# Four engines, four orders: how the attention chain and the third layer's chain are merged in the loop of a fused four-layer kernel

## The chip, the cores and the metric

One core of one Trainium2 chip. The engines are PE (TensorE), ACT (ScalarE), DVE (VectorE), POOL (GpSimd) and SP (SyncE, which issues DMAs). Each works through its own list of instructions in order; they meet by semaphores only. The metric is the device time of one execution, in microseconds (us).

## What is computed

Sixteen sequences of 128 tokens by 256 channels go through four layers, one after the other.

```python
x = L0(x, ctx, mask)   # 32 query heads on 8 key heads, softmax, projection, residual, layer norm
x = L1(x, ctx, mask)   # 16 heads over channels: softmax(q k), mean and std of v by it, then
                       # instance_norm(x) * std + mean
x = L2(x, ctx, mask)   # 16 heads, keys and values from layernorm(ctx): x + tanh(gate) * out
x = L3(x, ctx)         # RWKV-like: token shift, five mixes, r k v g w, and per head a state
                       # s = k v + w * s over the 128 tokens, out = r (u k v + s); group norm,
                       # gate, projection, residual; then a gated feed-forward with token shift
```

## The kernel before, in words

The sequences are taken in eight pairs. For one pair, the first three layers are the "attention chain", written as a Python generator of 46 steps on each engine (A0 to A45, a step ends at a `yield`); the fourth layer is the "third layer's chain" (layers are numbered from 0), 25 steps (L0 to L24). A step of the same number on two engines is the same place in the chain; on many engines a step holds no work. All are issued into five instruction streams by the function `turns`, once for each of PE, ACT, POOL and DVE: first attention for pair 0 alone, then a hardware loop of seven rounds (`Fori`, lines 257 to 261), in which attention of pair j and the third layer of pair j - 1 are merged by the string `ORDER` (line 85), and at the end the third layer of the last pair alone. One string serves all four engines. Within an engine nothing overtakes: a step that waits for a semaphore holds all that stands behind it in its engine's stream.

What lies in the steps, with the lines of the helpers by which the profile names them:

- A0: transposes of C and X (L355), copies CXT; POOL splits the mask. A1: projections of q and kv (L348, L350), ACT's copies QN and KN. A2: transposes (L361), KT copied by ACT (L760), QT by DVE (L1181).
- A3, A4: scores with mask, queries out (L460 or L462 mask passes, L468), DVE's maxima (L1156). A5: the maxima split (L1162 to L1168), transposed, QT copied. A6 to A13: scores with keys out, exponentials (L781, ACT), products (L474); in A10 DVE copies the first sequence's products, PE turns them back (L423), DVE normalises.
- A14 to A17: keys and values of layer 1 (L497), output projections, layer norm, queries of layer 1 (L512); POOL's rsqrt (L1008) in A14 and A16. A18: transposes L361, KT, QT. A19 to A22: 16 maxima (scores L527). A23: split (L1173), transposes, QT.
- A24 to A31: two units a step: scores (L536), exponentials, products (L544); in A28 DVE copies products and takes moments (L1307 to L1317). A32: turn back, mean and std, X2 (L1333 to L1339). A33: X2 transposed (L355), kv of layer 2. A34: queries. A35: transposes. A36, A37: maxima. A38: split. A39 to A42: exponentials, products (L598). A43 to A45: turn back, projection, X3 (L1368).
- L0: statistics of X3, copy X3L (L1405). L1: norm (L1390), transposes (L637), affine (L919, ACT), shift SX (L1398), XM (L1414). L2: projection of XM, tanh (L926). L3, L4, L5: the five mixes (L644), T5 (L1423, DVE), X5 (L1072, POOL); in L5 also the first decay matmul and its tanh (L932). L6: second decay matmul (L674), EW, WS, k. L7: v. L8: v turned (L688), r, g.
- L9 to L12: for two of eight d each: PE spreads v (L703), DVE multiplies (L1448) and scans (L1451); POOL multiplies by r (L1082) in its steps L10 to L13. L13: PE sums over heads (L713). L14: ACT copies the sums (T in the profile), PE turns them (L721, L725), DVE makes ATT and DD (L1462 to L1469). L15: gates (L1474 to L1479), squares on ACT (L964). L16: variance (L1483), root (L967). L17: Y on DVE (L1486 to L1490), Y turned (L637), copied (VT). L18: projection with Wo (L348, VT). L19: X4 (L1494) and statistics. L20: norm, transposes, affine. L21: shift and XKR (L1503). L22: the feed-forward's fk and fr (L348, T and W), relu, square, tanh (L978 to L982). L23: fv (L348, RR), OUT (L1508, L1511). L24: waits for the end.

The attention chain uses PSUM banks 0 to 5, the third layer's chain banks 6 and 7.

```python
        def turns(eng, attention, layer3):
            for _ in attention(0, True):
                pass
            eng.wait_ge(w3_in, 16 * N_WEIGHTS3)
            with eng.Fori(1, NPAIR) as j:
                a, b = attention(j, False), layer3(j - 1, False)
                for step in ORDER:
                    next(a if step == "A" else b)
```

Of the kernel before, what the change touches and what calls it, by code (L numbers as in the profile page):

```python
# [43 lines left out]
for _name, _n in (("q0", 256), ("kv0", 128), ("o0", 256), ("kv2", 512), ("q2", 256), ("o2", 256),  # L44
# [21 lines left out]
    dve=15, pool=6,  # L66
# [15 lines left out]

ORDER = "LALALALLALALALLAALALAAAALALAAALALAALAALALAALALAAALAAALALAALAALAAAAAAAAA"


def build(nc, x, ctx_in, mask0, mask1, mask2, wall, w1, maaw2, decw2, rows, bcast, cols, gate,
          ident, ident_h, ident_b, gsel, srep, out):
    with ExitStack() as ctx:  # L90
# [158 lines left out]
        def b16(bank):  # L249
            return PB[:, bank, :].bitcast(BF16)  # L250

        def turns(eng, attention, layer3):

            for _ in attention(0, True):
                pass
            eng.wait_ge(w3_in, 16 * N_WEIGHTS3)
            with eng.Fori(1, NPAIR) as j:
                a, b = attention(j, False), layer3(j - 1, False)
                for step in ORDER:
                    next(a if step == "A" else b)  # L260
                assert next(a, None) is None and next(b, None) is None
            for _ in layer3(NPAIR - 1, False):
                pass
# [69 lines left out]
        def _(pe):  # L333
# [283 lines left out]
            def layer3(j, first):  # L617
# [133 lines left out]
                pe.wait_ge(sem["l3_done"], at(j, "l3_done"))  # L751
                yield

            turns(pe, attention, layer3)


        @block.scalar
        def _(act):
# [154 lines left out]
            def layer3(j, first):  # L913
# [73 lines left out]
                act.wait_ge(sem["act3"], at(j, "act3", 3))  # L987
                yield

            turns(act, attention, layer3)  # L990


        @block.gpsimd
        def _(pool):
# [64 lines left out]
            def layer3(j, first):  # L1059
# [35 lines left out]
                yield  # L1095
                yield

            turns(pool, attention, layer3)


        @block.vector
        def _(dve):
# [410 lines left out]
                yield  # L1513
                yield

            turns(dve, attention, layer3)


# [43 lines left out]
```

## Time and profile before

| what | before |
|---|---|
| time, median of 3 (lowest to highest) | 1698.42 us (1691.76 to 1701.35) |
| the profiled execution | 1702.76 us, its span 1700.9 us |
| busy: PE, DVE, ACT, POOL | 1260.0, 879.4, 592.6, 245.5 us |
| mean granted TensorE clock | 0.802 of full speed |

A row of the timeline gives start, duration, engine, line, operation, what is written from what, the shape, how many of the same were merged (x4), and in brackets the idle time of the engine before it and what ended that. A granted clock of 1.00 is 2.4 GHz, 0.50 is 1.2 GHz.

### The profile page before, as it was taken

The page shows a single profiled execution, that of the slowest core. Times are in us where ns is not written, and L with a number is a line of the kernel's source. Part 1 is how long each engine was busy: PE and PEld are TensorE (multiplying, and loading weights), DVE is VectorE, ACT ScalarE, POOL GpSimd, SP SyncE. Part 2 cuts the span into 40 slices and gives each one's busy share as a digit, 9 for nine tenths or more (in the row PEclk, how much of TensorE's full clock was granted, in tenths as well). Part 3 has the DMA queues.
Part 4 walks back from the last instruction along what each step waited for, and adds up shares of the span by engine and source line. Part 5 has one row for each costly group of instructions (what it writes and reads, how often), then busy time and mean ns, then how long its engine had stood idle before and what let it go on. Part 6 is the DMA issues. An engine that isn't in the chain of part 4 may idle for free. (4 is left out here: it accounts for less than half of the span.)

```text
span 1700.9 us, 23531 instructions
## 1 busy us (share of the span) xinstructions
PE 1260.0 (74%) x9139; PEld 708.8 (42%) x9139; DVE 879.4 (52%) x1576; ACT 592.6 (35%) x874; POOL 245.5 (14%) x380
## 2 busy tenths in 40 slices
PE   4865896678957699576985779756896668957674
PEld 2423543255423554235542444424543255423433
DVE  6353458435573346723476435753458335682353
ACT  1335232442315423154323533335232442316311
POOL 0020213002120012200140011300213002120030
PEclk9958797678957789577995979867897688967766
DMA  4000000000000000000000000000000000000000
GB/s 155 1 15 1 4 1 8 8 8 5 1 8 7 9 4 1 15 1 12 1 9 7 7 5 1 8 7 7 6 1 9 7 8 2 2 1 1 7 0 7
DMA packets 16919, 15.47 MB, mean 9 GB/s; under 512 B 6068, under 2 KB 15764, under 8 KB 16535
## 3 DMA queue, kind: packets, MB, share of 16 engines
q1 hardware_dynamic: 16790, 13.69, 2.7%
q8 instruction: 90, 1.47, 0.4%
q14 instruction: 39, 0.31, 0.1%
HBM read 11.59 MB, written 2.10 MB: 8 GB/s over the span
## 5 line engine op out<-in xcount | busy, mean ns | idle before, releaser
L1156 DVE TENSOR_REDUCE NM<-PB 128x4 f32<-128x1024 f32 (+1 forms) x224 | 262.1, 1218 | 58.3 <-PE PB L468 50.9
L781 ACT ACTIVATE PROB<-PB 128x1024 f32<-128x1024 f32 x224 | 218.0, 1028 | 139.5 <-PE PB L468 93.0
L527 PE MATMUL PB<-KT,QT 25*128 25x256 f16 x512 | 72.7, 386 | 96.8 <-DVE NM L1156 87.0
L1062 POOL TENSOR_TENSOR RSTD<-VE,NHALF 128x2 f32<-128x2 f32 x16 | 12.0, 750 | 815.7 <-DVE VE L1385 815.7
L1082 POOL TENSOR_TENSOR A<-A,RR 128x512 f32<-128x512 f32 x64 | 82.2, 1288 | 293.7 <-DVE A L1451 293.7
L1451 DVE TENSOR_TENSOR_SCAN A<-WS,A 128x512 f32<-128x512 f32 x64 | 103.2, 1613 | 2.2
L462 PE MATMUL PB<-MP,IDB 128*128 128x512 bf16 x384 | 102.3, 406 | 1.2 <-ACT KT L760 1.2
L544 PE MATMUL PB<-PROB,V 128*32 128x256 f32 x1024 | 93.4, 498 | 11.1 <-DVE EX L1310 9.9
L460 PE MATMUL PB<-IDB,MP 128*128 128x512 bf16 x384 | 95.3, 385 | 1.1 <-ACT QT L760 1.1
L361 PE MATMUL PB<-IDH,QN 128*128 128x128 f16 x768 | 76.1, 268 | 26.4 <-DVE QN L1175 20.9
L536 PE MATMUL PB<-QT,KT 27*128 27x256 f16 x512 | 49.7, 330 | 55.7 <-ACT PROB L781 45.0
L760 ACT ACTIVATE QT<-PB 128x1024 f16<-128x1024 f16 x48 | 46.5, 1021 | 116.0 <-PE PB L361 116.0
L361 PEld LDWEIGHTS PB<-IDH,QN 128*128 128x128 f16 x768 | 65.0, 125 | 37.9 <-DVE QN L1175 23.4
L527 PEld LDWEIGHTS PB<-KT,QT 25*128 25x128 f16 x512 | 17.6, 104 | 150.3 <-DVE NM L1156 138.4
L1448 DVE TENSOR_TENSOR A<-PB,KS 128x508 f32<-128x508 f32 x64 | 42.4, 663 | 65.2 <-PE PB L703 65.1
L703 PE MATMUL PB<-VT,SREP 128*128 128x512 f32 x128 | 68.9, 651 | 4.4 <-DVE A L1448 3.9
L1072 POOL TENSOR_TENSOR A<-T,XNT 128x512 f32<-128x512 f32 x40 | 46.2, 1179 | 150.5 <-DVE T L1423 150.4
L760 ACT ACTIVATE QN<-PB 128x512 f16<-128x512 f32 x48 | 28.8, 601 | 109.3 <-PE PB L513 66.2
L760 ACT ACTIVATE KT<-PB 128x1024 f16<-128x1024 f16 x48 | 48.4, 1023 | 50.4 <-PE PB L361 49.9
L1192 DVE RECIPROCAL RS<-PB 128x32 f32<-128x32 f32 (+1 forms) x32 | 9.6, 301 | 102.3 <-PE PB L423 101.9
L348 PE MATMUL PB<-A,W 128*128 128x256 f32 (+1 forms) x224 | 58.4, 404 | 0.0
L423 PE MATMUL PB<-ID,OTT 128*128 128x128 f32 x320 | 46.3, 287 | 13.4 <-ACT OTT L760 9.2
(231 smaller groups left out, 2230.1 us busy)
## 6 DMA issues: line engine op xcount, KB each, us to landing
W<-in_wall SPq DMA_DIRECT2D x1, 2272.0 KB, 10.3
X<-in_x SPq DMA_DIRECT2D x8, 256.0 KB, 2.7
C<-in_ctx_in SPq DMA_DIRECT2D x8, 256.0 KB, 2.7
out_x<-OUT SPq DMA_DIRECT2D x8, 256.0 KB, 2.2
M<-in_mask SPq DMA_DIRECT2D x8, 128.0 KB, 2.1
W<-in_wall SPq DMA_DIRECT2D x1, 1024.0 KB, 7.6
W<-in_wall SPq DMA_DIRECT2D x1, 640.0 KB, 6.9
MXR<-in_mask SPq DMA_DIRECT2D x8, 64.0 KB, 2.9
```

What stands on the lines that cost most here:

```text
L348: last = mm(dst, lhs[c], weights[c], start=(c == 0), stop=(c == n - 1 and bias is None))
L361: last = pe.transpose(h16(bank)[:, P * k:P * k + P], src[:, P * k:P * k + P], IDH[:, :])
L460: mm(PB[:, bank + b, :], MP[:, n, c, :], IDB[:, None, :].broadcast_to([P, 4, P]), start=(n == 0), stop=False)
L462: mm(PB[:, bank + b, :], IDB[:, :], MP[:, n, c:c + 1, :].broadcast_to([P, 4, P]), start=(n == 0), stop=False)
L527: last = mm(PB[:, bank + b, D * k:D * k + D], QT[rows_, c, 4 * a + tt, :], KT[rows_, c, tt:8:4, :], start=True, stop=True)
L544: last = mm(PB[32 * jj:32 * jj + 32, 4 + tt // 2, D * (tt % 2):D * (tt % 2) + D], V1[:, c, H1 * half + 4 * tt + jj, :], PROB[:, slot + jj, ...
L703: mm(PB[:, 6 + d % 2, :], SREP[:, d, :], flat(VT3[:, :, :, :]), start=True, stop=True).then_inc(sem["vd3"], 1)
L760: return act.activation(o, a, ACT.Copy, scale=scale)
L781: act.activation(PROB[:, slot:slot + 2, :], PB[:, bank:bank + 2, :], ACT.Exp).then_inc(sem["exp_done"], 1)
L1082: tt(A3[:, d], A3[:, d], RR[:, :, :, :], ALU.mult).then_inc(sem["pr3"], 1)
L1156: dve.tensor_reduce(dst, PB[:, bank:bank + 2, :].rearrange("p b (h s) -> p b h s", s=width), X_AXIS, ALU.max, negate=True).then_inc(sem["m ...
L1451: dve.tensor_tensor_scan(A3[:, d].rearrange("p c b t -> p (c b t)"), WS[:, :, :, :].rearrange("p c b t -> p (c b t)"), A3[:, d].rearrange( ...
```

## The change

`ORDER` becomes four strings, one for PE, ACT, POOL and DVE, each with 46 As and 25 Ls, and `turns` takes the string of its engine. No step's contents change, and no semaphore.

```diff
-ORDER = "LALALALLALALALLAALALAAAALALAAALALAALAALALAALALAAALAAALALAALAALAAAAAAAAA"
+ORDER = {
+    "pe": "ALALLALALALLLLALAALAAALLAAAAAALAALAALALAAALAALAALALAALAAALALAAAAAAAAALA",
+    "act": "ALLALLALALLLALLLAALAAAAAAAALAAALLAAAAALLAAAAALLAALAALLAAALLAAALAAAAAAAA",
+    "pool": "LALLLALAAALLAALLLLLAALALALAAAAAAAAALALALAAAALLLAALAAAAAALLAAAALAAAAAAAA",
+    "dve": "LALALALALALAALLLLLAAAAALALALAAAAALALAAAALAAALAAALALALALALAALAAAAAAAAAAL",
+}
-        def turns(eng, attention, layer3):
+        def turns(eng, order, attention, layer3):
-                for step in ORDER:
+                for step in order:
-            turns(pe, attention, layer3)
+            turns(pe, ORDER["pe"], attention, layer3)
```

(and the same for act, pool and dve). Written out, with the steps numbered:

```
before  L0 A0 L1 A1 L2 A2 L3 L4 A3 L5 A4 L6 A5 L7 L8 A6 A7 L9 A8 L10 A9..A12 L11 A13 L12 A14..A16 L13 A17 L14
        A18 A19 L15 A20 A21 L16 A22 L17 A23 A24 L18 A25 L19 A26..A28 L20 A29..A31 L21 A32 L22 A33 A34 L23 A35
        A36 L24 A37..A45
PE      A0 L0 A1 L1 L2 A2 L3 A3 L4 A4 L5 L6 L7 L8 A5 L9 A6 A7 L10 A8..A10 L11 L12 A11..A16 L13 A17 A18 L14
        A19 A20 L15 A21 L16 A22..A24 L17 A25 A26 L18 A27 A28 L19 A29 L20 A30 A31 L21 A32..A34 L22 A35 L23
        A36..A44 L24 A45
ACT     A0 L0 L1 A1 L2 L3 A2 L4 A3 L5 L6 L7 A4 L8 L9 L10 A5 A6 L11 A7..A14 L12 A15..A17 L13 L14 A18..A22
        L15 L16 A23..A27 L17 L18 A28 A29 L19 A30 A31 L20 L21 A32..A34 L22 L23 A35..A37 L24 A38..A45
POOL    L0 A0 L1 L2 L3 A1 L4 A2..A4 L5 L6 A5 A6 L7 L8 L9 L10 L11 A7 A8 L12 A9 L13 A10 L14 A11..A19 L15 A20
        L16 A21 L17 A22..A25 L18 L19 L20 A26 A27 L21 A28..A33 L22 L23 A34..A37 L24 A38..A45
DVE     L0 A0 L1 A1 L2 A2 L3 A3 L4 A4 L5 A5 A6 L6..L10 A7..A11 L11 A12 L12 A13 L13 A14..A18 L14 A19 L15
        A20..A23 L16 A24..A26 L17 A27..A29 L18 A30 L19 A31 L20 A32 L21 A33 L22 A34 A35 L23 A36..A45 L24
```

## Rows read from the trace of the kernel before

**Rows 1.** The page, busy us of each engine, share of the span, instructions

```profile
PE 1260.0 (74%) x9139; PEld 708.8 (42%) x9139; DVE 879.4 (52%) x1576; ACT 592.6 (35%) x874; POOL 245.5 (14%) x380
```

**Rows 2.** One line's instructions: duration ns min/median/max, first and last start

```profile
L1405 DVE COPY X3L<-X x8: 419/419/421, 181.1 to 1605.3; 128x512 f32<-128x512 f32 x8
```

**Rows 3.** Timeline, steps A0 to A3 of the second round

```profile
389.98 1.02 ACT L919 ACTIVATE XNT<-PB,CV 128x256 f32<-128x256 f32 x2 [0.26 <-PE PB L637]
...
396.16 0.62 PE L361 MATMUL PB<-IDH,QN 128*128 128x128 f16 x8
...
398.05 1.14 PE L644 MATMUL PB<-XXT,MAA 32*128 32x256 f32 x8
...
400.14 2.85 PE L644 MATMUL PB<-XXT,MAA 32*128 32x256 f32 x8 [0.96 <-DVE T L1423]
...
402.93 2.74 PE L462 MATMUL PB<-MP,IDB 128*128 128x512 bf16 x6
```

**Rows 4.** Timeline, steps A6 to A14 of the second round

```profile
431.19 1.46 PE L460 MATMUL PB<-IDB,MP 128*128 128x512 bf16 x6
...
457.10 2.11 PE L703 MATMUL PB<-VT,SREP 128*128 128x512 f32 x4
...
458.06 1.82 DVE L1451 TENSOR_TENSOR_SCAN A<-WS,A 128x512 f32<-128x512 f32 x1
...
459.05 0.38 PE L497 MATMUL PB<-W,C 128*128 128x128 f32 x2
```

**Rows 5.** Timeline, steps A16 to A19 of the second round

```profile
470.90 4.68 PE L713 MATMUL PB<-A,GSEL 128*32 128x512 f32 x16
...
470.94 2.68 POOL L1082 TENSOR_TENSOR A<-A,RR 128x512 f32<-128x512 f32 x2
...
477.50 0.42 DVE L1278 SCALAR_TENSOR_TENSOR QN<-PB,QN 128x256 f16<-128x256 f32 x1 [2.69 <-ACT QN L760]
...
478.83 1.48 PE L721 MATMUL PB<-ID,T 128*128 128x128 f32 x7 [2.00 <-ACT T L760]
...
481.88 1.01 PE L361 MATMUL PB<-IDH,QN 128*128 128x128 f16 x8
...
482.07 0.69 DVE L1462 TENSOR_TENSOR ATT<-VN,PB 128x512 f32<-128x512 f32 x1 [4.16 <-PE PB L725]
...
487.56 4.62 DVE L1156 TENSOR_REDUCE NM<-PB 128x4 f32<-128x1024 f32 x4
```

**Rows 6.** Timeline, DVE's steps L16 and L17 and the split behind them

```profile
503.41 0.67 DVE L1483 TENSOR_REDUCE G<-EW 128x64 f32<-128x512 f32 x1
...
508.52 0.54 DVE L1486 RECIPROCAL G<-G 128x64 f32<-128x64 f32 x1
...
510.43 0.30 DVE L1173 TENSOR_SCALAR QN<-NM 128x64 f16<-128x64 f32 x1
```

**Rows 7.** Timeline, steps A24 to A29 of the second round

```profile
521.07 3.19 PE L348 MATMUL PB<-W,VT 128*128 128x256 f32 x8
...
524.63 5.69 ACT L781 ACTIVATE PROB<-PB 128x1024 f32<-128x1024 f32 x6 [4.18 <-PE PB L536]
...
536.45 1.02 ACT L919 ACTIVATE XNT<-PB,CV 128x256 f32<-128x256 f32 x2 [6.13 <-PE PB L637]
```

**Rows 8.** Timeline, steps A32 and A33 of the second round

```profile
551.14 3.43 PE L348 MATMUL PB<-T,W 128*128 128x256 f32 x8
...
552.39 0.75 DVE L1339 TENSOR_TENSOR X<-X,MXF 128x256 f32<-128x256 f32 x2
...
554.41 1.89 PE L348 MATMUL PB<-W,T 128*128 128x256 f32 x8
...
556.14 0.38 PE L355 MATMUL PB<-ID,X 128*128 128x128 f32 x2
```

**Rows 9.** Windows: stretch, length, each engine's busy us, granted clock, DMA share, GB/s

```profile
402.00:407.00 5.00, 5.00 (x20) 1.66 (x19) 2.29 (x5) 0.00 (x0) 2.84 (x3) 0.50 0.00 0
478.80:486.00 7.20, 6.62 (x48) 6.36 (x48) 3.82 (x6) 1.54 (x2) 3.27 (x7) 0.53 0.00 1
```

More of the change, by code:

```diff
@@ L81 @@
 OF_EACH = list(PER)[:list(PER).index("x_in")]
-ORDER = "LALALALLALALALLAALALAAAALALAAALALAALAALALAALALAAALAAALALAALAALAAAAAAAAA"
+ORDER = {
+    "pe": "ALALLALALALLLLALAALAAALLAAAAAALAALAALAALAAALAALALAALALAAALALAAAAAAAAALA",
+    "act": "ALLALLALALLLALLLAALAAAAAAAALAAALLAAAAALLAAAAALLAALAALLAAALLAAALAAAAAAAA",
+    "pool": "LALLLALAAALLAALLLLLAALALALAAAAAAAAALALALAAAALLLAALAAAAAALLAAAALAAAAAAAA",
+    "dve": "LALALALALALAALLLLLAAAAALALALAAAAALALAAAALAAALAAALALALALALAALAAAAAAAAAAL",
+}
 def build(nc, x, ctx_in, mask0, mask1, mask2, wall, w1, maaw2, decw2, rows, bcast, cols, gate,
@@ L988, in layer3 @@
                 yield
-            turns(act, attention, layer3)
+            turns(act, ORDER["act"], attention, layer3)
         @block.gpsimd
@@ L1096, in layer3 @@
                 yield
-            turns(pool, attention, layer3)
+            turns(pool, ORDER["pool"], attention, layer3)
         @block.vector
@@ L1514, in layer3 @@
                 yield
-            turns(dve, attention, layer3)
+            turns(dve, ORDER["dve"], attention, layer3)
 def kernel(**inputs):
```

## Prediction

> **What bounds the kernel now.** I read the page first. PE is busy for 74% of the span, DVE for half of it, ACT and POOL for less [rows 1], so no engine is full, and what counts is who waits for whom inside a round of the loop. The copy of X3 into X3L runs once in each round; from its first to its last start lie seven rounds of (1605.3 - 181.1) / 7 = 203.5 us [rows 2]. The change touches these seven rounds alone: the first attention before the loop and the last third layer behind it are issued as they were. Then I followed one round, the second (from about 384 to 589 us), through the timeline, and set the new order of each engine against it. Read in each row the start, the duration and, in brackets, what ended the idle time. All terms are us per round; minus is earlier.
>
> **Part 1, A0 to A3.** On PE the projection A1 now stands ahead of the transposes of L1, and on ACT the affine step of L1 stands ahead of A1's copies. The affine began at 389.98 [rows 3]; it now has to wait until A1's matmuls are over, and A1's copies queue behind it, on ACT, though their data are there. I count +3.1 for A2 from that. But PE's second pair of mixes (L4) leaves its place ahead of A3: there the two mixes of L3 were over at 398.05 + 1.14 = 399.2, and then PE waited for DVE's T5, ran two mixes and began A3 at 402.93 [rows 3]. These 3.7 go. A3 begins at 3.1 - 3.7 = -0.6.
>
> **Part 2, A3 to A14.** Two mixes now come behind A3, 1.14 at the full rate [rows 3], and some 0.2 more is lost where PE waits for the tanh of L5 and at once needs it in L6. The first pair of state matmuls (L9) moves from behind A7 to ahead of A6, so the first scores of A6, begun at 431.19 before [rows 4], start 2.6 later, but the same pair (near 1.85, four matmuls as in [rows 4]) is then missing between A7 and A8, so what is left behind A7 is -0.6 + 1.35 = +0.75. L12 moves ahead of A11 to A13. Its second matmul needs DVE's product of d = 5, which stands behind a scan of 1.82 beside POOL [rows 4]; PE idles there for about 1.0, and the products of A11 to A13 queue behind, and A14 behind them. A14 (459.05 before [rows 4]): +0.75 + 1.0 = +1.75.
>
> **Part 3, A14 to A18, the gain.** L13's matmuls took 4.68, because the last POOL product (470.94 plus 2.68) stood behind POOL's rsqrt of A16 [rows 5]. From the end of that product, 473.6, the rest took until 475.5. POOL now has L13 ahead of A14, and the sixteen matmuls, four side by side at some 0.9 a group, need an estimated 3.6: -1.0. L14 leaves its place ahead of A18. There PE had waited 2.00 for ACT's copy of the sums and then turned them, so A18 began at 481.88 although DVE had given its last input at 477.50 + 0.42 [rows 5]: -3.85. A18 begins at 1.75 - 1.0 - 3.85 = -3.1.
>
> **Part 4, the maxima of A19 to A22.** This is the DVE-bound stretch. L14 now lies between A18 and A19 on PE and on DVE: DVE's four operations of L14 (482.07 to 484.9) need PE's last matmul of it, and the sixteen maxima, from 487.56 on, queue behind them [rows 5]. At half clock A18 takes 3.55 and L14 3.15 after it; from 478.8 that gives 485.5, plus 2.86 on DVE is 488.3: A19 begins at +0.75. At the full clock A18 takes 4 x 0.47 (as in A2 [rows 3]) and L14 some 2.0: 482.7 + 2.86 = 485.6, A19 at -2.0. The granted clock was 0.53 there in the trace of before, behind an idle stretch of PE [rows 9]; the new order has less idle ahead of A18 (1.1, not the 2.00), so I take the middle, -0.6. Out of the stretch go L16 (0.67) and L17 (508.52 to 510.43) [rows 6], which now run under the first exponentials, where DVE had nothing: -2.5 with the gaps around them. The end of A23 comes at -3.1, with ends of -1.75 and -4.5.
>
> The Trainium skill bears on this choice (TensorE: Matmul & The Clock Gate, section "What's actually happening"): it says that the throttled state is the default and that activity releases it. By that rule the fuller PE ahead of A18 would speak for the end of -4.5; the row of A3, where PE had been working between waits and was granted 0.50, shows that a few gaps are enough to lose the clock.
>
> **Part 5, the exponentials of A24 to A31.** L18 stood behind A24, took 3.19 on PE and left ACT without scores for 4.18 [rows 7]. Now the short L17 stands there (1.1), and L18 behind A26: it needs ACT's copy of Y, which is queued behind the exponentials of A26 and A27, so PE waits 1.1 to 1.4 and ACT then about 3. L20 moves behind A29, and ACT's affine behind all exponentials; before, two exponentials waited 6.13 behind that affine [rows 7]. Followed through at half clock this loses 0.4, at the full clock it gains 0.9: -0.25.
>
> **Part 6, A32 to A36.** L22 (551.14 to about 556.3) stood ahead of A33 and held it until 556.14, though X2 was finished 3.0 earlier (552.39 plus 0.75) [rows 8]. Now A33 and A34 go first and L22 stands ahead of A35. These 3.0 come back only in part: A33 then falls into the stretch in which fk3 ran at half rate (3.43, against 1.89 for fr3 [rows 8]), L22 is still paid ahead of A35, and L23 is now ahead of A36 on DVE, where its two operations of 0.7 hold the first maximum by 1.0. From 0 (clock kept) to +1.65: +0.8.
>
> **Parts at nothing.** Steps that only mark a place move for free. POOL's other moves put no wait ahead of a step that another engine wants: its mask split is over long before A3, and X5 of L5 and L6 comes in time for L7 and L8. SP's queue is not edited; its store of OUT waits for l3_done, which comes a microsecond or two later in the round, and the next OUT is written a round later. No DMA ends a wait in the loop's rows that I read. The scan of rows 4 already ran beside a product of POOL, so where the two meet otherwise I put no term; the bound is a few tenths either way.
>
> **The sum.** -0.6 + 1.35 + 1.0 - 1.0 - 3.85 + 2.5 (A19 against A18, middle) - 2.5 - 0.25 + 0.8 = -2.55 per round, 7 rounds: -17.9. The profiled execution took 1702.76 us (span 1700.9 and 1.9 around it), 0.26% over the median of 1698.42. 1702.76 - 17.9 = 1684.9, and in the scale of the median 1681. At half clock in parts 4 to 6 the sum is +0.3 per round, at the full clock -5.4.
>
> **Rivals.** (1) Same: the gain of part 3 is eaten by L14 ahead of the maxima and by L22 ahead of A35, all at half clock: +0.3 x 7 = +2, 1700. For it speaks that PE had 0.50 to 0.53 in these stretches before [rows 9]; against it, that the new order closes some of the gaps. (2) Much faster: the clock stays up in A18 and L14, and again in A33: -5.4 x 7 = -38, 1661. For it: the shorter idle ahead of A18; against it: the maxima themselves leave PE mostly idle, so the clock falls again behind them. (3) Slower, by the clock at A3: PE now idles some 2.7 between L1's transposes and L2, since L2 waits for the affine (1.0) and for DVE's shift and XM (0.7 and 0.9). Six mask passes took 2.74 at half clock [rows 3] and 1.46 at the full one [rows 4]. Of A3's four units two had paid that before; if the idle stretch makes the other two pay it, 2 x 1.28 = +2.6 comes on top of +0.3: 2.9 x 7 = +20, 1718. It decides from 0.9 more than rival 1, that is when A3 is granted half clock for one to two us more than the 5 of rows 9. (4) That the orders do nothing is hardly possible: the four engines do part ways.
>
> **How the numbers follow.** My forecast, 1681, has 0.42, with its own range 1668 to 1692; rival 2 0.14; rival 1 0.23; rival 3 0.21. A measurement of this kernel can tell about 0.5% from no change, that is 1690 to 1707. Of the forecast's 0.42, 0.04 lies above 1690. So faster is 0.38 + 0.14 = 0.52, same 0.23 + 0.04 = 0.27, slower 0.21. The range, 1662 to 1711, leaves out half of rival 2 and somewhat over half of rival 3, 0.07 + 0.12.
>
> **What would show it.** A round by the X3L copy near 201.0. A3 begins about 0.6 sooner after that copy, A14 about 1.75 later, A18 about 3 sooner; the wait of PE for ACT's copy in L14 is gone; the last maximum of A22 comes 2 to 4 sooner; ACT's 6.13 ahead of the affine is gone, and its 4.18 is shared between two shorter gaps; X2's transposes follow X2 at once. Wrong would be: A14 later by more than 3, A19 later than before in the round, or A36 no sooner than the end of A23 gained. The weakest step is the clock, since every term of parts 4 to 6 has two values by it.

## The result and the profile after

| | before | after |
|---|---|---|
| time, median of 4 each | 1697.58 us (1691.76 to 1701.35) | 1613.66 us (1612.41 to 1615.57) |
| ratio, with its 95% interval | | 0.951 (0.948 to 0.954) |
| the profiled execution, its span | 1702.76 us, 1700.9 us | 1615.57 us, 1613.7 us |
| mean granted TensorE clock | 0.802 | 0.833 |
| one round, by the X3L copy | 203.5 us | 190.7 us |

The kernel became 84 us faster; 18 were predicted, to 1681 us, with 1662 as the low end of the range. The sign was right, the size was not.

**One correction first.** In the diff above, and in the order of PE written out below it, eight characters of PE's string are miscopied, and part 5 was worked with them. The kernel runs this string; it issues L16 behind A22, L17 behind A25, L18 behind A27 and L20 behind A30, each one step of the attention chain later than printed there. The other three strings are right.

```python
    "pe": "ALALLALALALLLLALAALAAALLAAAAAALAALAALAALAAALAALALAALALAAALALAAAAAAAAALA",
```

The order that was printed got a run of its own (`copied`, below). It explains a part of the miss, not the whole.

The page of after, busy us and share of the span, as in [rows 1], and the X3L copy, as in [rows 2]:

```profile
PE 1189.8 (74%) x9139; PEld 666.5 (41%) x9139; DVE 874.8 (54%) x1576; ACT 591.6 (37%) x874; POOL 247.3 (15%) x380
```

```profile
L1410 DVE COPY X3L<-X x8: 418/420/421, 182.5 to 1517.6; 128x512 f32<-128x512 f32 x8
```

PE runs the same 9139 matmuls in 70 us less, at a mean granted clock of 0.833 instead of 0.802. The rounds take (1517.6 - 182.5) / 7 = 190.7 us. Seven rounds of 12.8 us less are 89 us, which is all of the gain: 1702.76 - 1615.57 = 87.2.

To set the second rounds against each other I count from the X3L copy that opens them. In the trace of before it is this row:

```profile
385.88 0.42 DVE L1405 COPY X3L<-X 128x512 f32<-128x512 f32 x1
```

and in that of after this one, with the rows of PE, ACT and DVE that answer to [rows 3 to 5] behind it (start, duration, engine, line, operation, idle time before it and what ended that):

```profile
371.30 0.30 PE L360 MATMUL PB<-ID,C 128*128 128x128 f32 x1 [2.33 <-issue]
...
373.51 0.42 DVE L1410 COPY X3L<-X 128x512 f32<-128x512 f32 x1
...
374.46 0.47 PE L360 MATMUL PB<-ID,C 128*128 128x128 f32 x1 [2.86 <-issue]
...
384.67 3.38 PE L353 MATMUL PB<-XM,W 128*128 128x256 f32 x8 [2.75 <-DVE XM L1419]
...
391.48 1.45 PE L467 MATMUL PB<-MP,IDB 128*128 128x512 bf16 x6 [0.16 <-ACT KT L765]
...
447.76 0.39 PE L502 MATMUL PB<-W,C 128*128 128x128 f32 x2
...
458.89 1.92 PE L718 MATMUL PB<-A,GSEL 128*32 128x512 f32 x16
...
462.17 0.62 PE L366 MATMUL PB<-IDH,QN 128*128 128x128 f16 x8
...
462.90 0.42 DVE L1283 SCALAR_TENSOR_TENSOR QN<-PB,QN 128x256 f16<-128x256 f32 x1 [1.02 <-ACT QN L765]
...
463.17 1.02 ACT L765 ACTIVATE T<-PB 128x1024 f32<-128x1024 f32 x1
...
464.29 1.04 PE L726 MATMUL PB<-ID,T 128*128 128x128 f32 x8
...
466.17 0.69 DVE L1467 TENSOR_TENSOR ATT<-VN,PB 128x512 f32<-128x512 f32 x1
...
468.94 4.61 DVE L1161 TENSOR_REDUCE NM<-PB 128x4 f32<-128x1024 f32 x4
```

The last row is the first of the sixteen maxima, at 468.94 - 373.51 = 95.4 in the round; before it was 487.56 - 385.88 = 101.7 [rows 5]. The rows of the exponentials and of what follows, which answer to [rows 7, 8]:

```profile
494.15 1.28 ACT L786 ACT_TABLE_LOAD   x1
495.44 3.77 ACT L786 ACTIVATE PROB<-PB 128x1024 f32<-128x1024 f32 x4
...
504.67 0.60 ACT L765 ACTIVATE VT<-PB 128x512 f32<-128x512 f32 x1
...
506.15 1.99 PE L353 MATMUL PB<-W,VT 128*128 128x256 f32 x8
...
508.51 1.94 ACT L786 ACTIVATE PROB<-PB 128x1024 f32<-128x1024 f32 x2 [1.41 <-PE PB L541]
...
512.18 3.77 ACT L786 ACTIVATE PROB<-PB 128x1024 f32<-128x1024 f32 x4 [1.73 <-PE PB L541]
...
516.19 1.02 ACT L924 ACTIVATE XNT<-PB,CV 128x256 f32<-128x256 f32 x2 [0.24 <-PE PB L642]
...
523.89 0.75 DVE L1344 TENSOR_TENSOR X<-X,MXF 128x256 f32<-128x256 f32 x2
...
524.70 3.12 PE L353 MATMUL PB<-W,XH 128*128 128x512 f32 x4
...
540.42 4.61 DVE L1161 TENSOR_REDUCE NM<-PB 128x8 f32<-128x1024 f32 x4
```

L18 begins at 506.15 without having waited, and ACT's longest pause between two exponentials is 1.73 us, where it had been 6.13 and 4.18 [rows 7]. Two rows of before, for the load of the exponential's table and the first maximum of A36, complete the table:

```profile
515.38 1.28 ACT L781 ACT_TABLE_LOAD   x1
...
567.79 4.62 DVE L1156 TENSOR_REDUCE NM<-PB 128x8 f32<-128x1024 f32 x4 [0.70 <-PE PB L592]
```

Read in this way, the second round was (us behind the X3L copy; minus is sooner):

| step | before | after | moved | predicted | `copied` |
|---|---|---|---|---|---|
| A3, first mask pass | 17.0 | 18.0 | +1.0 | -0.6 | |
| A14, first matmul | 73.2 | 74.3 | +1.1 | +1.75 | |
| A18, first transpose | 96.0 | 88.7 | -7.3 | -3.1 | |
| A19, first maximum | 101.7 | 95.4 | -6.3 | -0.6 | 95.8 |
| A24, load of the exponential's table | 129.5 | 120.6 | -8.9 | -3.1 | 121.0 |
| X2 complete | 167.3 | 151.1 | -16.2 | -3.35 | 156.6 |
| A36, first maximum | 181.9 | 166.9 | -15.0 | -2.55 | 173.7 |

So two stretches hold the miss: A14 to A19 (7.4 won, 2.35 predicted) and the exponentials, A24 to X2 (7.3 won, 0.25 predicted). The first six rounds of after are even; those of before run from 200.1 to 208.0 us, and its second, 205.2, is 1.7 above the mean. Against the mean of before's rounds 2 to 6 the moves are about 1 us smaller: A18 -6.3, A19 -5.3, X2 -15.0, A36 -13.3.

The granted clock of the stretches, in the windows view (length, busy us of PE, PEld, DVE, ACT and POOL with counts, clock, DMA share, GB/s), of after and, for the exponentials, of before:

```profile
462.00:466.00 4.00, 3.85 (x50) 3.60 (x49) 2.86 (x10) 3.73 (x6) 3.57 (x10) 1.00 0.29 84
495.40:516.00 20.60, 16.74 (x192) 7.69 (x192) 5.89 (x16) 15.71 (x18) 0.70 (x1) 0.86 0.00 1
470.00:486.00 16.00, 7.06 (x48) 1.53 (x48) 15.81 (x17) 0.99 (x1) 0.64 (x2) 0.52 0.00 1
```

```profile
516.70:544.30 27.60, 21.16 (x188) 8.97 (x188) 8.33 (x22) 16.01 (x18) 0.70 (x1) 0.69 0.01 1
```

### The profile page after: what moved, and what is told of

Its sections match the earlier page's. It is cut to its first block and busy times, and to the rows that moved or that the text cites. A ratio compares the mean times of both kernels' runs of the same rounds, so it can differ in the third digit from the quotient of the medians.

```text
span 1613.7 us, 23531 instructions
## 1 busy us (share of the span) xinstructions
PE 1189.8 (74%) x9139; PEld 666.5 (41%) x9139; DVE 874.8 (54%) x1576; ACT 591.6 (37%) x874; POOL 247.3 (15%) x380
## 5 line engine op out<-in xcount | busy, mean ns | idle before, releaser
L366 PE MATMUL PB<-IDH,QN 128*128 128x128 f16 x768 | 72.6, 260 | 43.5 <-DVE QN L1180 37.9
L467 PE MATMUL PB<-MP,IDB 128*128 128x512 bf16 x384 | 93.9, 380 | 2.3 <-ACT KT L765 2.1
L1191 DVE COPY OTT<-PB 128x1024 f32<-128x1024 f32 x16 | 19.6, 1225 | 128.9 <-PE PB L549 106.5
L549 PE MATMUL PB<-PROB,V 128*32 128x256 f32 x1024 | 79.9, 437 | 10.3 <-DVE EX L1315 9.9
L366 PEld LDWEIGHTS PB<-IDH,QN 128*128 128x128 f16 x768 | 60.2, 119 | 60.0 <-DVE QN L1180 43.8
L541 PE MATMUL PB<-QT,KT 27*128 27x256 f16 x512 | 42.6, 321 | 40.8 <-ACT PROB L786 30.5
L465 PEld LDWEIGHTS PB<-IDB,MP 128*128 128x128 bf16 x384 | 33.7, 98 | 53.1 <-issue 18.1
```

The costliest lines, as they stand in the source:

```text
L366: last = pe.transpose(h16(bank)[:, P * k:P * k + P], src[:, P * k:P * k + P], IDH[:, :])
L465: mm(PB[:, bank + b, :], MP[:, n, c, :], IDB[:, None, :].broadcast_to([P, 4, P]), start=(n == 0), stop=False)
L467: mm(PB[:, bank + b, :], IDB[:, :], MP[:, n, c:c + 1, :].broadcast_to([P, 4, P]), start=(n == 0), stop=False)
L549: last = mm(PB[32 * jj:32 * jj + 32, 4 + tt // 2, D * (tt % 2):D * (tt % 2) + D], V1[:, c, H1 * half + 4 * tt + jj, :], PROB[:, slot + jj, ...
```

## The experiments

Each ratio is against the kernel before, timed in the same job; the median of after is 1613.66. "Us per round" is the difference of times over the seven rounds; the kernel after was not timed again beside the experiments, and the medians of the kernel before in the different jobs lie between 1697.58 and 1704.80, so less than 1 us a round can't be told. Only the strings of `ORDER` change, unless it is said.

### The order that the prediction was worked with

`copied`: the PE string as printed ahead of the prediction.

```diff
-    "pe": "ALALLALALALLLLALAALAAALLAAAAAALAALAALAALAAALAALALAALALAAALALAAAAAAAAALA",
+    "pe": "ALALLALALALLLLALAALAAALLAAAAAALAALAALALAAALAALAALALAALAAALALAAAAAAAAALA",
```

> The PE string as it was miscopied ahead of the prediction: L17 behind A24, L18 behind A26 and L20 behind A29 on PE, one step earlier than in the changed kernel; all else as changed. If the prediction's working was right for the order that it followed: about 1681 us. If its terms for A18 to A23 were mis-sized (the trace of after puts the first maximum of A19 at 95.4 us of the round where the prediction had 101): about 1635, that is the changed kernel's 1614 plus some 3 us in each of seven rounds for L18's wait behind the exponentials.

Measured: 1652.73 us, 0.9697 (0.9628 to 0.9766). It fell between the two expectations. The printed order costs 39 us, 5.6 a round, against the right one, so part 5 could not have given the right size. But the order that the prediction did work out is still 28 us faster than its 1681: in the table, `copied` already has A19 at -5.9 and A24 at -8.5. Parts 3 and 4 were wrong by themselves.

Three kernels then move one step each of PE to where that order has it (L16 was not tried alone). In `pe_l18` L18 stands behind A26, in `pe_l20` L20 behind A29, in `pe_l17` L17 behind A24:

```diff
 after
-    "pe": "ALALLALALALLLLALAALAAALLAAAAAALAALAALAALAAALAALALAALALAAALALAAAAAAAAALA",
 pe_l18
+    "pe": "ALALLALALALLLLALAALAAALLAAAAAALAALAALAALAAALALAALAALALAAALALAAAAAAAAALA",
 pe_l20
+    "pe": "ALALLALALALLLLALAALAAALLAAAAAALAALAALAALAAALAALALALAALAAALALAAAAAAAAALA",
 pe_l17
+    "pe": "ALALLALALALLLLALAALAAALLAAAAAALAALAALAALAALAAALALAALALAAALALAAAAAAAAALA",
```

> The changed kernel with PE's L18 one step earlier, behind A26 instead of A27. If L18's wait for ACT's copy, queued behind four exponentials, and the scores held behind L18 are the cost: 3 to 4 per round, 1635 to 1642 us. If not L18: 1614 to 1620.

> The changed kernel with PE's L20 one step earlier, behind A29 instead of A30: PE then waits for DVE's norm with the last scores behind it. 1.5 to 2.2 per round: 1624 to 1629 us; 1614 if the exponentials have slack there.

> The changed kernel with PE's L17 one step earlier, behind A24 instead of A25: its four transposes at half clock lie ahead of the third pair of scores. Some 1.0 per round, 1621 us; 1614 if the scores have slack.

Measured: `pe_l18` 1637.91 us, 0.9616 (0.9564 to 0.9669); `pe_l20` 1636.20, 0.9602 (0.955 to 0.9654); `pe_l17` 1611.55, 0.9456 (0.9406 to 0.9507). L18 early costs 24 us (3.5 a round), as expected; L20 early 23 (3.2 a round), more than expected; L17 early nothing. The second rounds of `pe_l18` and of `pe_l20` show why:

```profile
505.83 0.60 ACT L765 ACTIVATE VT<-PB 128x512 f32<-128x512 f32 x1
...
506.49 1.99 PE L353 MATMUL PB<-W,VT 128*128 128x256 f32 x8 [1.51 <-ACT VT L765]
...
508.85 3.77 ACT L786 ACTIVATE PROB<-PB 128x1024 f32<-128x1024 f32 x4 [2.41 <-PE PB L541]
```

```profile
512.90 0.66 PE L642 MATMUL PB<-ID,XH 128*128 128x128 f32 x4 [2.14 <-DVE XH L1395]
...
513.92 1.94 ACT L786 ACTIVATE PROB<-PB 128x1024 f32<-128x1024 f32 x2 [2.19 <-PE PB L541]
```

PE waits 1.51 us for ACT's copy of Y (VT), with the scores of the next step queued behind, and ACT then lacks scores for 2.41. This is the mechanism of part 5, there put at 1.1 to 1.4 and about 3. With L20 it is DVE's norm XH, 2.14 and 2.19. One step later neither wait is there.

### One stretch at a time put back to the old order

`l14_back`: L14 ahead of A18 again, on PE and DVE. `max_old`: L16 behind A21 and L17 behind A22 on PE, ACT and DVE, and L15 behind A19 on ACT. `exp_old`: L16 to L20 at the old places on the three engines, and L15 on ACT as in `max_old`. `front_old`: L0 to L12. `tail_old`: L21 to L24. In short, PE's strings (those of ACT and DVE follow in the same way):

```diff
 after
-    "pe": "ALALLALALALLLLALAALAAALLAAAAAALAALAALAALAAALAALALAALALAAALALAAAAAAAAALA",
 l14_back
+    "pe": "ALALLALALALLLLALAALAAALLAAAAAALALAAALAALAAALAALALAALALAAALALAAAAAAAAALA",
 max_old
+    "pe": "ALALLALALALLLLALAALAAALLAAAAAALAALAALALALAAAAALALAALALAAALALAAAAAAAAALA",
 exp_old
+    "pe": "ALALLALALALLLLALAALAAALLAAAAAALAALAALALALAALALAAALAAALAAALALAAAAAAAAALA",
 front_old
+    "pe": "LALALALLALALALLAALALAAAALALAAALAALAALAALAAALAALALAALALAAALALAAAAAAAAALA",
 tail_old
+    "pe": "ALALLALALALLLLALAALAAALLAAAAAALAALAALAALAAALAALALAALALALAALAALAAAAAAAAA",
```

> The changed kernel with L14 ahead of A18 again on PE and DVE. Prediction's theory (the move of L14 helps A18 by 3 but the maxima wait for it, net -0.6 at A19): 1614 + 7 x 0.6 = 1618 us. Rival from the trace of after (A18's first half needs the first sequence's queries alone, so it runs right behind A17 at the full clock, and A19 comes 6.3 sooner): 1614 + 7 x 6.3 = 1658.

> The changed kernel with L16 and L17 back between the maxima (L16 behind A21, L17 behind A22) on PE, ACT and DVE. Both theories: DVE's 2.5 us per round come back onto the stretch that it bounds, 1614 + 7 x 2.5 = 1631 us. If those operations had been free among the maxima: 1614.

> The changed kernel with L16 to L20 at their old places on PE, ACT and DVE, so that L18 stands behind A24 and the affine of L20 ahead of the tenth exponential. Prediction's theory: 2.5 + 0.25 per round, 1614 + 7 x 2.75 = 1633 us. Rival (the exponentials of A24 to A31 got 7.3 us shorter through these moves): 1614 + 7 x 9.8 = 1682.

> The changed kernel with L0 to L12 at their old places on PE, ACT and DVE. Prediction's theory (parts 1 and 2: these moves delay A14 by 1.75 per round): 1614 - 7 x 1.75 = 1601 us. From the traces (A14 begins 74.3 us into the round after and 73.2 on the mean of the rounds before): 1606, and the rounds should differ from one another again in A3, as before. If the early moves are part of the gain: over 1617.

> The changed kernel with L22 behind A32, L23 behind A34 and L24 behind A36 again on PE, ACT and DVE (L21 on DVE ahead of A32). Prediction's theory (part 6: this group of moves costs 0.8 per round): 1614 - 7 x 0.8 = 1608 us. From the traces, where the stretch from the transposes of mean and std to the end of A45 takes 40.6 us after and 38.8 before: 1614 - 7 x 1.8 = 1601. If the moves help: over 1617.

| kernel | time, us | ratio (95%) | cost against after, us per round |
|---|---|---|---|
| l14_back | 1656.95 | 0.9716 (0.9647 to 0.9784) | 6.2 |
| max_old | 1634.77 | 0.9593 (0.9526 to 0.966) | 3.0 |
| exp_old | 1685.15 | 0.9886 (0.9817 to 0.9956) | 10.2, of it 7.2 beyond max_old |
| front_old | 1619.87 | 0.9525 (0.948 to 0.9571) | 0.9, the intervals overlap |
| tail_old | 1614.96 | 0.9478 (0.9428 to 0.9528) | 0.2, the intervals overlap |

The gain lies in three places: L14 behind A18 (6.2 a round), L16 and L17 out of the maxima (3.0, the term of part 4 was 2.5) and L18 to L20 among the exponentials (7.2). They add up to 16.4, and the whole change brings 12; each undo is priced with the other two in place, and the prices don't add. By the ratios, each against the kernel before of its own job, the first two are some 1 us a round smaller. All five keep POOL's new string. The new orders of the front and of the tail bring nothing that these runs can tell.

### One part alone, on the old order

`l14_alone`: the common old order for all four engines, with L14 behind A18. `l14_own`: the same for PE and DVE only, so that ACT still copies the sums ahead of A18. `l14_own_pool`: the same with the new string of POOL. `one_pe`: the new string of PE for all four engines.

```diff
 the old common order, and in it L14 behind A18
-"LALALALLALALALLAALALAAAALALAAALALAALAALALAALALAAALAAALALAALAALAAAAAAAAA"
+"LALALALLALALALLAALALAAAALALAAALAALALAALALAALALAAALAAALALAALAALAAAAAAAAA"
 l14_alone:     pe, act, pool, dve take the second
 l14_own:       pe, dve take the second; act, pool the first
 l14_own_pool:  as l14_own, but pool takes its string of the change
 one_pe:        all four take PE's string of the change
```

> The kernel before with one edit: L14 behind A18 instead of ahead of it, in the one common order of all four engines. Prediction's theory: -3.85 at A18, of which 2.5 is lost ahead of the maxima, 1698 - 7 x 1.35 = 1689 us. Rival (this move is worth 6.2 per round by itself, and engines' own orders aren't needed for it): 1698 - 7 x 6.2 = 1655.

> The kernel before, with L14 behind A18 on PE and DVE alone; ACT keeps its copy of the sums (its L14) ahead of its key copies of A18, POOL keeps its order. The common order with L14 behind A18 ran at 1697, no faster than before, with PE waiting 2.03 us for ACT's copy. If it is ACT's own order that makes the move pay: 2.0 to 3 per round, 1697 - 7 x 2.5 = 1680 us. If it is the half clock of L13 and L14 or POOL's late product instead: 1692 to 1697.

> As l14_own, and POOL takes its new string, which has the last product of L13 ahead of the rsqrt of A14. If POOL's product behind the rsqrt held L13 (the prediction's 1.0, in the traces up to 2.5 with the half clock behind it): 7 to 17 us faster than l14_own, about 1668. If not: the same as l14_own.

> All four engines take PE's new string: one common order again. If the gain lies in where L14 and L16 to L20 stand and not in the engines' orders differing: 1614 to 1630 us. If each engine needs its own: 1650 or more, with DVE's L17 and ACT's copy for L18 as the places where it is lost, since a common order puts the DVE part of a step no earlier than PE's part.

Measured: `l14_alone` 1697.10 us, 0.9975 (0.9947 to 1.0002); `l14_own` 1682.28, 0.9885 (0.9846 to 0.9924); `l14_own_pool` 1668.43, 0.9804 (0.9764 to 0.9843); `one_pe` 1780.50, 1.0457 (1.0428 to 1.0486). `l14_alone` came out slower than both of its expectations, the other three within theirs. The same move of L14 can't be told from nothing in a common order and is worth 16 us if ACT keeps its copy ahead of A18. The rows of `l14_alone` and, last, the one of `l14_own` that answers to its L726:

```profile
475.52 0.62 PE L366 MATMUL PB<-IDH,QN 128*128 128x128 f16 x8
...
476.62 1.02 ACT L765 ACTIVATE KT<-PB 128x1024 f16<-128x1024 f16 x1
...
477.84 1.02 ACT L765 ACTIVATE KT<-PB 128x1024 f16<-128x1024 f16 x1 [0.19 <-PE PB L366]
...
478.76 1.02 ACT L765 ACTIVATE T<-PB 128x1024 f32<-128x1024 f32 x1
...
479.83 1.97 PE L726 MATMUL PB<-ID,T 128*128 128x128 f32 x8 [2.03 <-ACT T L765]
...
483.36 0.69 DVE L1467 TENSOR_TENSOR ATT<-VN,PB 128x512 f32<-128x512 f32 x1 [3.79 <-PE PB L730]
```

```profile
473.26 1.04 PE L726 MATMUL PB<-ID,T 128*128 128x128 f32 x8
```

ACT's copy of the sums (T) stands behind its two copies of KT, PE waits 2.03 for it, and in this round L14 then runs at half the speed: 1.97 for the matmuls that take 1.04 in `l14_own` and in after. (Of the rounds 2 to 7 this holds in two; in the other four they took 1.09 behind the same wait.) The old wait of 2.00 [rows 5] has only moved. In after ACT copies T at 463.17, while PE is still in A18, and the matmuls of L14 follow A18 without a pause. POOL's string is worth 14 us more. With it the last product of L13 no longer stands behind POOL's rsqrt. How long L13 takes depends on that product and on the clock. The rows are those of L13 in the second round of `l14_own_pool` (granted 0.50), the window of L13 in the second round of before (0.50 as well), and L13 in the fourth round of before, where the clock was 1.00 and the product late:

```profile
465.60 3.64 PE L718 MATMUL PB<-A,GSEL 128*32 128x512 f32 x16
```

```profile
470.00:474.00 4.00, 4.00 (x19) 1.44 (x19) 3.24 (x7) 0.99 (x3) 3.70 (x4) 0.50 0.00 0
```

```profile
880.29 1.91 PE L713 MATMUL PB<-A,GSEL 128*32 128x512 f32 x12
...
882.38 1.05 PE L713 MATMUL PB<-A,GSEL 128*32 128x512 f32 x2 [0.18 <-POOL A L1082]
...
883.79 1.04 PE L713 MATMUL PB<-A,GSEL 128*32 128x512 f32 x2 [0.36 <-POOL A L1082]
```

L13 takes 4.68 with the late product at half clock, 4.54 with it at the full clock, 3.64 with the early product at half clock and 1.92 with it at the full clock, as in after. So POOL's string brings 1.0 at half clock, and the 2.8 won in after take the full clock besides.

`one_pe` shows the same from the other side: the order of PE, taken by all, is slower than the old one. The loss begins at the start of the round, where PE waits for DVE twice, and not at L17 and L18 alone, as was expected.

```profile
406.56 1.11 PE L642 MATMUL PB<-ID,XH 128*128 128x128 f32 x4 [2.73 <-DVE XH L1395]
...
410.43 3.92 PE L353 MATMUL PB<-XM,W 128*128 128x256 f32 x8 [2.76 <-DVE XM L1419]
```

The second wait stands in after as well (384.67, 2.75), the first does not. They are only a part: A3 begins 25.0 us into the second round (18.0 in after), A14 at 86.8 (74.3), and X2 is complete at 178.7 (151.1). The rest of the loss was not followed row by row.

### Can the clock in the maxima be raised, and what came of it

In the maxima PE is granted half the clock (0.52 in the window 470 to 486 of after). `warm` adds four matmuls behind each score unit of the second sequence in A21 and A22; `warm_tail` is `warm` with the tail of `tail_old`.

```diff
                             unit_pair(2 * (m % 2), c, n).then_inc(sem["max_scores"], 1)
+                            if base == AT1 and c == 1:
+                                for _ in range(4):
+                                    mm(PB[:, 7, 0:P], IDH[:, :], IDH[:, :], start=True, stop=True)
```

> The changed kernel with four extra matmuls (128 columns, identity on identity, into bank 7, which nothing reads then) behind each of the scores of A21 and A22, where PE stood idle 0.5 of each 1.13 us at half clock. They compute nothing that is used. If the half clock behind the maxima costs the transposes of A23 and the first scores and products of A24 (1.89 against 1.06, 1.94 against 1.07): 2 to 3.4 per round less, 1590 to 1600 us. If something else sets A24: 1614.

> As warm, and L21 to L24 at their old places (the kernel with that edit alone ran as fast as the changed one, 1615, with rounds of 191.5 and 194.5 us). If the two savings add up: 1.6 per round under warm, 1580 to 1590 us. If the clock at A18 decides, which that edit had at half rate: the same as warm or slower.

Measured: `warm` 1603.35 us, 0.942 (0.9378 to 0.9462); `warm_tail` 1583.49, 0.9311 (0.9277 to 0.9344). `warm` came out 3 us above its expected range and `warm_tail` within it, and both for another reason than the one named. The window of the maxima in `warm`:

```profile
470.00:486.00 16.00, 11.10 (x80) 4.17 (x76) 15.81 (x16) 0.00 (x0) 0.00 (x0) 0.50 0.00 0
```

PE is busy for 11.10 us of the 16 instead of 7.06, and is still granted 0.50. In the part with the extra matmuls it is busy throughout, at the same clock:

```profile
477.00:485.00 8.00, 8.00 (x60) 3.39 (x59) 8.00 (x8) 0.00 (x0) 0.00 (x0) 0.50 0.00 0
```

What had changed is the start of the round. In before and in after PE stands idle twice there: behind the branch of the loop (371.30 above, 2.33) and again behind its first matmul (374.46, 2.86). In `warm` the second pause is gone. The 32 matmuls are also issued once ahead of the loop, so they move the whole loop along PE's instruction stream. Two kernels tell this apart: `shift` and `shift_tail` have the extra matmuls only in the first attention, ahead of the loop, and rounds without any.

```diff
-                            if base == AT1 and c == 1:
+                            if first and base == AT1 and c == 1:
```

> The kernel after with 32 extra matmuls on PE, but only in the first attention, ahead of the loop; the rounds of the loop are those of the kernel after. The kernel with the extra matmuls inside the loop and ahead of it took 1603.35 us, its maxima were still granted 0.50, and what it had lost was PE's second idle gap of some 2.9 us behind the branch that opens each round. Theory (what removes that gap is where PE's instructions of the loop lie in the stream, since the extra instructions ahead of the loop shift them all): the second gap is gone here too, rounds near 188 to 189.5, 1590 to 1606 us. Rival (the extra work inside each round removes it, or brings the gain in another way): rounds of 191, both gaps, 1611 to 1616 us.

> The same 32 matmuls ahead of the loop, with L21 to L24 at their old places on PE, ACT and DVE, so that it differs from the 1583.49 us kernel only in that no round of the loop has extra matmuls. Theory (the place in the stream counts): second gap gone, 1575 to 1588 us. Rival (the extra matmuls in each round count): both gaps, 1610 to 1617 us, as without them.

Measured: `shift` 1598.43 us, 0.9416 (0.9354 to 0.9478); `shift_tail` 1582.11, 0.9304 (0.9246 to 0.9362). With and without extra work in the rounds the times can't be told apart (1603.35 and 1598.43, with runs that overlap; 1583.49 and 1582.11); the place in the stream does it. The row of the waits view that counts these pauses (us in total, times, longest), for before, after and `shift`, and the start of the second round of `shift`:

```profile
PE PB L355 <- issue: 32.8, 12, 3.1
```

```profile
PE PB L360 <- issue: 30.8, 12, 3.0
```

```profile
PE PB L360 <- issue: 15.6, 6, 2.8
...
366.00 0.66 PE L360 MATMUL PB<-ID,C 128*128 128x128 f32 x2 [2.67 <-issue]
```

Six of the twelve pauses are gone (two in each round but the first, now one), 30.8 - 15.6 = 15.2 us, and the time is 1613.66 - 1598.43 = 15.2 us lower. That the two agree to a tenth is chance: the runs of `shift` spread over 9 us. `shift_tail`, and `warm_tail` beside it, beat both kernels of this case, by 30 to 32 us under after.

With the stream shifted the old tail is worth 16 us (1598.43 to 1582.11; their runs, 1596.19 to 1605.41 and 1578.99 to 1584.22, lie apart), and without the shift nothing. Part 6 had priced the new tail at +0.8 a round; so its sign was right, and something in the unshifted kernel takes the gain away. The rounds hint at how. In after six of the seven rounds take 191.0 to 191.2 us; with `tail_old` three of the middle ones take 194.5 to 194.8 and others 191.1 to 191.5; in `max_old` the middle ones lie within 194.1 to 195.0, in `l14_back` at 197.8 to 198.0, in `exp_old` at 201.1 to 201.7. In these kernels most rounds fall on a few lengths some 3.4 us apart, so a change of a few tenths may be rounded away or count for much more. What makes these steps wasn't settled by a run.

## Why the prediction was wrong, point by point

**Part 1 and rival 3, A0 to A3.** A3 came 1.0 later, not 0.6 sooner: PE idles 2.75 ahead of L2 and L2's projection runs at half speed (3.38), as rival 3 had it. But the price of rival 3 did not come: A3 itself was granted the full clock. Its first pass takes 1.45 for six, where [rows 3] had 2.74, and the last maximum of A4 lies at 32.9 in the round, before at 34.9. The term was small, and `front_old` shows that the sum of parts 1 and 2 can't be told from nothing.

**Part 2.** A14 at +1.1 (predicted +1.75) is near, but by luck: A3 to A14 was to grow by 2.35 and grew by 0.1, and A3 was 1.6 later than part 1 had it. The two misses nearly cancel.

**Part 3, first failed step.** I put A18 at -3.1; it came at -7.3, 4.2 sooner. Two things were wrong. I let A18 begin when the queries of the second sequence were ready, but A18 turns the first sequence first: in after it begins at 462.17, right behind A17 and 1.15 ahead of the end of DVE's last queries (462.90 plus 0.42). That is some 1.2 of the 4.2. The other 3.0 lie ahead of it, since these queries themselves ended 2.2 sooner in the round and not 0.75 later. Most of that is L13, which took 1.92 instead of 4.68: the 0.9 a group that I took for it was its speed at half clock (0.50 in the window 470 to 474 of before), and in after it ran at the full one. At half clock the estimate of 3.6 was right (`l14_own_pool`, 3.64).

**Part 4, second failed step.** Between the two clocks I took the middle, -0.6 for A19, with -2.0 at the full clock. A18 and L14 ran at the full clock (1.00 in the window 462 to 466). The lower end -2.0 and the 4.2 of part 3 make -6.2; measured -6.3. The reason given for the middle, fewer idle times ahead of A18, spoke for the full clock. `l14_back` bears it out: with L14 ahead of A18 again, PE waits 2.00 for ACT's copy, and L14 and A18 run near half clock (0.50, and 0.53 to 0.60) in each of its rounds 2 to 7; in after, without the wait, both run at 1.00 in each. The first rows of L14 and of A18 in its second round:

```profile
467.76 1.97 PE L726 MATMUL PB<-ID,T 128*128 128x128 f32 x8 [2.00 <-ACT T L765]
...
471.09 1.01 PE L366 MATMUL PB<-IDH,QN 128*128 128x128 f16 x8
```

A wait alone does not decide it: behind the 2.03 of `l14_alone` the clock was half in two rounds and full, or nearly, in four. What else decides is open. The rest of part 4, L16 and L17 out of the maxima, was right: A19 to A24 shrank by 2.6 (predicted 2.5, undo in `max_old` 3.0).

**Part 5, third failed step.** It was worked with the miscopied order, and taken as nearly a wash. In that order the exponentials, A24 to X2, won 2.2 (37.8 to 35.6, column `copied`); in the right one 7.3. The two waits that make the difference are those of `pe_l18` and `pe_l20`. Even for its own order the part was short by 2. The granted clock in the exponentials rose from 0.69 to 0.86 (516.7 to 544.3 of before, 495.4 to 516.0 of after), in `copied` to 0.84 (498.3 to 523.1), and I had again taken a value between the two clocks; but the end at the full clock, -0.9, falls short as well, and the other 1.3 stay open. Between `copied` and after the clock differs little, so their difference lies in the waits.

**Part 6.** X2 to A36 grew by 1.2 (predicted 0.8): right, and the half-rate matmuls moved to where it was said, with 0.60 of the clock behind X2 in after (524.70, four of 512 columns in 3.12 us).

**The parts at nothing** held. No row shows SP or a DMA ending a wait in the rounds that were read.

**Rivals and chances.** Rival 2, the clock staying up, was nearest: right for A18 and L14, wrong for A33 (0.60 behind X2). It got 0.14, and its price of -38 us was the sum of the low ends. It was too small by the start of A18, 4.2 in the second round, and by the exponentials, -7.3 where it had -0.9. The prediction named the clock as its weakest step, and took for parts 4 to 6 values between the ends; parts 4 and 5 came out at or beyond their low ends, part 6 did not. That the full clock of one stretch brings that of the next is not shown: between A18 and the exponentials lie the maxima, with 0.52. For the low end the prediction cited the rule of the Trainium skill (TensorE: Matmul & The Clock Gate, section "What's actually happening") that activity releases the clock, and set the row of A3 against it. In A18, L14 and the exponentials the trace agrees with that rule; in the maxima of `warm` it does not, where by the profile PE was busy for 8.00 of 8.00 us and was granted 0.50.

## What to carry to other kernels

Where several engines work through two chains, give each engine an order of its own: the same move of a step could not be told from nothing in a common order and was worth 16 us where the engine that feeds it could go ahead, so for every moved step look up who makes its input and let that engine run one step ahead. A short wait of PE can cost twice, by its length and by what runs at half the clock behind it: price both (in `l14_back` both came in every round, in `l14_alone` in two of six). And before a small edit of a loop is judged, look at the pauses with no releaser at the start of each round: they can come and go with the place of the loop in the instruction stream, and hide or fake a per cent.

## What the runs showed of the hardware that was not expected

- **The place of a loop in PE's stream is worth 1%.** 32 matmuls ahead of the loop took away one pause of 2.5 to 3.0 us in each of six rounds, 15.2 us in all, with the rounds' own work unchanged. The Trainium skill (Runtime: NRT & Kernel Launch, section "Instruction fetch mechanics") says that instructions are fetched ahead in blocks, and that a taken branch to an instruction that is not at hand stops the engine until the block is fetched. The pause behind the branch, and that the other one comes and goes with the place in the stream, agree with that; that a block begins behind the first matmul of the round is not shown by any run. All thirteen kernels here that change the orders alone have both pauses (twelve in each trace, 29.9 to 32.8 us in all), so in this they are compared alike, and no other pause of PE of over 1 us without a releaser lies in their rounds.
- **More work in a stretch did not raise the clock.** PE busy for 11.10 of 16 us in the maxima, and within that for 8.00 of 8.00, was granted 0.50; with 7.06 of 16 it was 0.52.
- **In the changed kernel the rounds repeat to 0.2 us, and its variants lie on a few lengths,** near 191.1, 194.5, 198 and 201.4 us. Not all kernels do so (before: 200.1 to 208.0). The cause stays open.
